# Last tile of a fused mixer kernel: int8 product first, gates multiplied beforehand, VO product and store in two halves of columns

**Profile.** The page is one execution under the profiler, slowest core; times in us unless marked ns, Lnnn a source line. Parts: engine busy times, 40 slices in busy tenths (PEclk is TensorE's granted clock), DMA queues, the critical chain, the costliest instruction groups (busy, mean ns, idle before and its releaser), DMA issues.

```text
span 877.2 us, 14293 instructions
## 1 busy us (share of the span) xinstructions
PE 855.2 (97%) x4189; PEld 424.9 (48%) x4189; DVE 810.5 (92%) x1253; ACT 716.5 (82%) x1175; POOL 684.9 (78%) x653
## 2 busy tenths in 40 slices
PE   3899999999999999999999999999999999999997
PEld 3444544544444445444454454544545445445443
DVE  6999999999999999999999999999999999998862
ACT  6878888888888888888888888888888888888862
POOL 1568878778888778887877878877888787788775
PEclk9999999999999999999999999999999999999999
DMA  9213333333333333333333333333333333332221
GB/s 326 64 40 118 103 102 100 99 108 96 96 108 100 108 97 96 106 102 102 98 99 108 102 91 107 102 108 101 92 107 102 101 102 96 108 90 61 67 62 59
DMA packets 108655, 88.38 MB, mean 101 GB/s; under 512 B 73804, under 2 KB 73816, under 8 KB 108632
## 3 DMA queue, kind: packets, MB, share of 16 engines
q1 hardware_dynamic: 108632, 88.12, 34.5%
HBM read 37.75 MB, written 33.55 MB: 81 GB/s over the span
## 4 chain that ended last, share of the span: by engine, by line
PE 94%; DVE 0%; issue 0%; DVEq 0%
PE VO_ps L358 13%; PE VO_ps L360 13%; PE VO_ps L359 13%; PE F_ps L370 13%; PE R_ps L360 13%; PE R_ps L359 12%; PE R_ps L358 12%; PE XT L296 6%; DVE gate L679 0%; DVE gate L671 0%; DVE x_sb L673 0%; DVEq L222 0%; DVEq L670 0%; DVE bn L638 0%
## 5 line engine op out<-in xcount | busy, mean ns | idle before, releaser
L823 POOL TENSOR_TENSOR gate<-gate 128x512 f32<-128x512 f32 x128 | 162.8, 1272 | 132.7 <-ACT gate L478 132.5
L358 PE MATMUL VO_ps<-wvo_hi,v_hi 128*128 128x512 f16 x512 | 194.1, 379 | 0.6 <-DVE wvo_lo L585 0.6
L358 PE MATMUL R_ps<-wr_hi,r_hi 128*128 128x512 f16 x512 | 194.0, 379 | 0.0
L359 PE MATMUL R_ps<-wr_lo,r_hi 128*128 128x512 f16 x512 | 194.0, 379 | 0.0
L360 PE MATMUL R_ps<-wr_hi,r_lo 128*128 128x512 f16 x512 | 194.0, 379 | 0.0
L359 PE MATMUL VO_ps<-wvo_lo,v_hi 128*128 128x512 f16 x512 | 194.0, 379 | 0.0
L360 PE MATMUL VO_ps<-wvo_hi,v_lo 128*128 128x512 f16 x512 | 194.0, 379 | 0.0
L608 DVE TENSOR_TENSOR_SCAN state<-decay,state,XT 128x512 f32<-128x512 f32 x128 | 163.0, 1273 | 23.6 <-ACT W L437 21.5
L827 POOL TENSOR_TENSOR gate<-gate 128x512 f32<-128x512 f32 x127 | 161.7, 1273 | 18.2
L797 POOL TENSOR_TENSOR r_lo<-r,r_hi 128x512 f16<-128x512 f32 x128 | 148.8, 1162 | 19.1 <-ACT r_hi L442 19.1
L832 POOL TENSOR_TENSOR x_sb<-x_sb,gate 128x512 f32<-128x512 f32 x127 | 161.7, 1273 | 0.3
(11 more groups left out here) (110 smaller groups left out, 1189.1 us busy)
## 6 DMA issues: line engine op xcount, KB each, us to landing
x_sb<-in_L_attn_x_dram SPq DMA_DIRECT2D x128, 256.0 KB, 2.7
out_dram<-x_sb SPq DMA_DIRECT2D x128, 256.0 KB, 2.3
yT<-y SPq DMA_TRANSPOSE x128, 2.5
gate<-in_L_attn_Wo_dram SPq DMA_DIRECT2D x1, 1024.0 KB, 7.3
wv_in<-in_L_attn_Wv_dram SPq DMA_DIRECT2D x1, 1024.0 KB, 9.7
gate<-in_L_attn_Wr_dram SPq DMA_DIRECT2D x1, 1024.0 KB, 11.8
rhs_in<-in_L_ffn_rhs_dram SPq DMA_DIRECT2D x1, 1024.0 KB, 13.8
mixrows<-n_L_attn_time_mix_v_dram SPq DMA_DIRECT2D x1, 2.0 KB
```

The costliest lines, as they stand in the source:

```text
L358: pe.matmul(bank[:, :], hi[:, g, c, cols], w_hi[:, c, :], start=(c == 0), stop=False)
L359: pe.matmul(bank[:, :], hi[:, g, c, cols], w_lo[:, c, :], start=False, stop=False)
L823: pool.tensor_tensor(sf[:, r % 2, :], sf[:, r % 2, :], f1[:, r % 2, :], ALU.mult).then_inc(silu_done, 1)
```

**Starting point.**

- time, median of 3 runs: 879.43 us
- profiled execution: its time / its span: 879.03 us / 877.2 us
- busy: PE / DVE / ACT / POOL: 97% / 92% / 82% / 78%
- chain that ended last: PE 94%
- store of a tile, issue to landing: 256.0 KB, 2.3 us (median of 128)
- granted TensorE clock, mean: 0.998

**Task.**

```python
def reference(x, time_decay, time_mix_v, time_mix_r, Wv, Wr, Wo, rhs):
    xn = layernorm(x)
    # mixer
    d = exp(-exp(time_decay))
    prev[t] = state;  state = xn[t] + state * d          # scan over the tokens
    v_in = xn * time_mix_v + prev * (1 - time_mix_v)
    r_in = xn * time_mix_r + prev * (1 - time_mix_r)
    s = sigmoid(r_in @ Wr.T) * ((v_in @ Wv.T) @ Wo.T)
    # int8 product
    q_lhs, lhs_scale = quantise(xn, per token);  q_rhs, rhs_scale = quantise(rhs, per column)
    f = (q_lhs @ q_rhs) * lhs_scale * rhs_scale
    return x + s * (f * sigmoid(f))
```

**Change tried.** It concerns the last tile. TensorE does its int8 product ahead of R, into a bank of its own (XT_ps[0]), and its VO product in two halves of 256 columns, each 12 matmuls, in two banks. ScalarE does the last tile's sigmoid of f1 in the slot before. VectorE multiplies sf by f1 (GpSimd did that) and the product by sr, ahead of VO; then it does for each half of the columns a multiply from PSUM and the addition to x. The last tile is stored in two halves, each as soon as its addition is done.

```diff
@@ -47,6 +47,7 @@
     NT = B * TB
     SEQ = TB
     GTOK = GT * P
+    HALF = H // 2
     assert HC == GT and TB == RING and H == 512 and GTOK == 512
     GS = TB // GT
 
@@ -138,6 +139,7 @@
         XT_ps = [psum("XT0"), psum("XT1")]
         W_ps = [psum("W0"), psum("W1")]
         tr_ps, tv_ps = W_ps
+        last_banks = [VO_ps, XT_ps[1]]
         v32_ps = Y_ps
         wo_banks = [Y_ps, R_ps, VO_ps, F_ps]
         wr_banks = [R_ps, F_ps, R_ps, F_ps]
@@ -172,6 +174,7 @@
         v_hi_done, r_hi_done, v_lo_done, r_lo_done = sem("v_hi_done"), sem("r_hi_done"), sem("v_lo_done"), sem("r_lo_done")
         R_done, VO_done, F_done = sem("R_done"), sem("VO_done"), sem("F_done")
         sr_done, f1_done, sf_done, p2_done = sem("sr_done"), sem("f1_done"), sem("sf_done"), sem("p2_done")
+        VO_half, last_step, part_out = sem("VO_half"), sem("last_step"), sem("part_out")
         silu_done, prod_done, out_done = sem("silu_done"), sem("prod_done"), sem("out_done")
 
         block = ctx.enter_context(nc.Block())
@@ -260,7 +263,12 @@
                     sp.dma_start(x_sb[:, ring, :], x_rows[bass.ds((u + 15) * P, P), :]).then_inc(x_loaded[ring], 16)
                 if live(u, 4):
                     turn_rows(u, r)
-                if live(u, 0):
+                if ending(u):
+                    for h in range(2):
+                        sp.wait_ge(part_out, h + 1)
+                        sp.dma_start(out_rows[bass.ds(u * P, P), h * HALF:(h + 1) * HALF],
+                                     x_sb[:, r % RING, h * HALF:(h + 1) * HALF]).then_inc(out_stored[r % RING], 16)
+                elif live(u, 0):
                     wait(sp, out_done, u + 1)
                     sp.dma_start(out_rows[bass.ds(u * P, P), :], x_sb[:, r % RING, :]).then_inc(out_stored[r % RING], 16)
 
@@ -268,7 +276,7 @@
             for u in range(-1, NT):
                 slot(u, u % SEQ)
             for ring in range(RING):
-                sp.wait_ge(out_stored[ring], 16 * (NT // RING))
+                sp.wait_ge(out_stored[ring], 16 * (NT // RING) + (16 if ring == RING - 1 else 0))
 
 
         @block.tensor
@@ -349,15 +357,15 @@
                 pe.wait_ge(wvo_ready, 2)
                 multiply_wvo(3)
 
-            def fp32_product(bank, hi, lo, w_hi, w_lo, g, j, hi_done, lo_done, group_end):
+            def fp32_product(bank, hi, lo, w_hi, w_lo, g, j, hi_done, lo_done, group_end, out=slice(0, H)):
                 cols = slice(j * P, (j + 1) * P)
                 for c in range(HC):
                     if j == 0:
                         wait(pe, hi_done, group_end - HC + c + 1)
                         wait(pe, lo_done, group_end - HC + c + 1)
-                    pe.matmul(bank[:, :], hi[:, g, c, cols], w_hi[:, c, :], start=(c == 0), stop=False)
-                    pe.matmul(bank[:, :], hi[:, g, c, cols], w_lo[:, c, :], start=False, stop=False)
-                    last = pe.matmul(bank[:, :], lo[:, g, c, cols], w_hi[:, c, :], start=False, stop=(c == HC - 1))
+                    pe.matmul(bank[:, out], hi[:, g, c, cols], w_hi[:, c, out], start=(c == 0), stop=False)
+                    pe.matmul(bank[:, out], hi[:, g, c, cols], w_lo[:, c, out], start=False, stop=False)
+                    last = pe.matmul(bank[:, out], lo[:, g, c, cols], w_hi[:, c, out], start=False, stop=(c == HC - 1))
                 return last
 
             def int8_product(u, r):
@@ -365,9 +373,11 @@
                     pe.wait_ge(wq_ready, 1)
                     pe.wait_ge(rscale_ready, 1)
                 wait(pe, q_done, u + 2)
-                wait(pe, f1_done, u + 1)
+                if not closing(u):
+                    wait(pe, f1_done, u + 1)
+                bank = XT_ps[0] if closing(u) else F_ps
                 for c in range(HC):
-                    last = pe.matmul(F_ps[:, :], qT[:, (r + 1) % GT, c * P:(c + 1) * P], wq[:, c, :],
+                    last = pe.matmul(bank[:, :], qT[:, (r + 1) % GT, c * P:(c + 1) * P], wq[:, c, :],
                                      start=(c == 0), stop=(c == HC - 1))
                 last.then_inc(F_done, 1)
 
@@ -379,14 +389,19 @@
                     if isinstance(u, int) and u == -1:
                         pe.wait_ge(wr_ready, HC)
                         pe.wait_ge(rinv_ready, 1)
+                    if closing(u):
+                        int8_product(u, r)
                     wait(pe, sr_done, u + 1)
                     fp32_product(R_ps, r_hi, r_lo, wr_hi, wr_lo, g, j, r_hi_done, r_lo_done, group_end).then_inc(R_done, 1)
                     if isinstance(u, int) and u == -1:
                         pe.wait_ge(wvo_ready, HC)
+                    wait(pe, p2_done, u + 1)
                     if closing(u):
-                        int8_product(u, r)
-                    wait(pe, p2_done, u + 1)
-                    fp32_product(VO_ps, v_hi, v_lo, wvo_hi, wvo_lo, g, j, v_hi_done, v_lo_done, group_end).then_inc(VO_done, 1)
+                        for h in range(2):
+                            fp32_product(last_banks[h], v_hi, v_lo, wvo_hi, wvo_lo, g, j, v_hi_done, v_lo_done, group_end,
+                                         slice(h * HALF, (h + 1) * HALF)).then_inc(VO_half, 1)
+                    else:
+                        fp32_product(VO_ps, v_hi, v_lo, wvo_hi, wvo_lo, g, j, v_hi_done, v_lo_done, group_end).then_inc(VO_done, 1)
                 if live(u, 1) and not closing(u):
                     int8_product(u, r)
                 if live(u, 6):
@@ -464,6 +479,11 @@
                 wait(act, yT_done[r % 2], pairs(u, r, 2) * 16 + 16)
                 act.activation(y[:, r % 2, :], xn[:, (g % 2) * GT + j, :], ACT.Copy, scale=linv[:, g, j:j + 1]).then_inc(y_done, 1)
 
+            def sigmoid_f(u, r):
+                wait(act, f1_done, u + 1)
+                wait(act, out_done, u - 1)
+                act.activation(sf[:, r % 2, :], f1[:, r % 2, :], ACT.Sigmoid).then_inc(sf_done, 1)
+
             def receptance(u, r):
                 wait(act, R_done, u + 2)
                 act.activation(sr[:, (r + 1) % 2, :], R_ps[:, :], ACT.Sigmoid, scale=wback[:, 1:2]).then_inc(sr_done, 1)
@@ -472,10 +492,10 @@
                 if live(u, 5):
                     mix_x_r(u, r)
                     mix_x_v(u, r)
-                if live(u, 0):
-                    wait(act, f1_done, u + 1)
-                    wait(act, out_done, u - 1)
-                    act.activation(sf[:, r % 2, :], f1[:, r % 2, :], ACT.Sigmoid).then_inc(sf_done, 1)
+                if live(u, 0) and not ending(u):
+                    sigmoid_f(u, r)
+                if closing(u):
+                    sigmoid_f(u + 1, r + 1)
                 if live(u, 2):
                     integers(u, r)
                 if live(u, 1):
@@ -662,15 +682,26 @@
                     dve.wait_ge(rscale_ready, 1)
                 if ending(u):
                     dve.wait_ge(out_done, u - 1)
-                dve.scalar_tensor_tensor(out=f1[:, r % 2, :], in0=F_ps[:, :], scalar=lscale[:, (r // GT) % GS, r % GT:r % GT + 1],
+                F_bank = XT_ps[0] if ending(u) else F_ps
+                dve.scalar_tensor_tensor(out=f1[:, r % 2, :], in0=F_bank[:, :], scalar=lscale[:, (r // GT) % GS, r % GT:r % GT + 1],
                                          in1=rscale[:, :], op0=ALU.mult, op1=ALU.mult).then_inc(f1_done, 1)
 
             def last_output(u, r):
-                dve.wait_ge(silu_done, u + 1)
-                dve.wait_ge(p2_done, u + 1)
-                dve.tensor_tensor(sf[:, r % 2, :], sf[:, r % 2, :], p2[:, r % 2, :], ALU.mult).then_inc(prod_done, 1)
-                dve.wait_ge(prod_done, u + 1)
-                dve.tensor_tensor(x_sb[:, r % RING, :], x_sb[:, r % RING, :], sf[:, r % 2, :], ALU.add).then_inc(out_done, 1)
+                both, mine = sf[:, r % 2, :], x_sb[:, r % RING, :]
+                dve.wait_ge(sf_done, u + 1)
+                dve.tensor_tensor(both, both, f1[:, r % 2, :], ALU.mult).then_inc(last_step, 1)
+                dve.wait_ge(last_step, 1)
+                dve.wait_ge(sr_done, u + 1)
+                dve.tensor_tensor(both, both, sr[:, r % 2, :], ALU.mult).then_inc(last_step, 1)
+                dve.wait_ge(last_step, 2)
+                dve.wait_ge(out_done, u - 1)
+                for h in range(2):
+                    cols = slice(h * HALF, (h + 1) * HALF)
+                    dve.wait_ge(VO_half, h + 1)
+                    dve.scalar_tensor_tensor(out=p2[:, r % 2, cols], in0=last_banks[h][:, cols], scalar=wback[:, 0:1], in1=both[:, cols],
+                                             op0=ALU.mult, op1=ALU.mult).then_inc(p2_done, 1)
+                    dve.wait_ge(p2_done, u + 1 + h)
+                    dve.tensor_tensor(mine[:, cols], mine[:, cols], p2[:, r % 2, cols], ALU.add).then_inc(part_out, 1)
 
             def gate_v(u, r):
                 wait(dve, sr_done, u + 2)
@@ -699,7 +730,7 @@
                     row_maximum(u, r)
                 if live(u, 5):
```

(2 more changed lines are left out.)

**Predicted.** The prediction took the tail's chain through TensorE's VO product, then VectorE and the store, as the bound. Savings of 1.25 (VectorE) + 0.3 (store) - 0.1 (TensorE) = 1.45 us gave 878.0 us, range 877.3 to 879.0.

**Outcome.** New time over old: 0.9984, so close to no change.

The changed kernel takes 877.92 us (median of 22 runs, 877.48 to 878.28) against 879.38 us (22 runs, 879.04 to 879.66): 1.46 us less, a ratio of 0.9984 with a 95% interval of 0.9977 to 0.999. The forecast was 878.0 us.

The account below looks back on a forecast made before the run.

Parts of the forecast that it names:

- TensorE's work keeps its length: Last tile's VO on TensorE: 24 matmuls of 256 columns at half the 0.216 us pitch, 0.1 us allowed in all.
- an unchanged pitch: Last tile's VO on TensorE: 256-column matmuls still every 0.216 us, costing 2.6 us more, 880.6 us; a slower kernel got 0.03.
- The 128-column float32 transposes: TensorE: about 0.15 us busy each, not a quarter of 0.216; at 0.15 the 24 matmuls cost 1.0 us more, 879.0 us.
- The gates' products are done before VO's second half: Last tile: sigmoid of R to about 870.5 us, multiply behind it to about 871.2, just about when VO's first half ends.
- VectorE behind VO: After VO, two operations on 256 columns, 1.1 us with gaps where 2.36 stood: 1.25 us saved.
- The store: End of the kernel: the last store has half the bytes, estimated 0.3 us off its 2.5 us.

**Why the prediction was right, and which of its terms were off.**

**Main cause.** The kernel is 1.46 us faster because less stands behind the last matmul of the last tile. Before, VectorE did three operations of 512 columns there (multiply, product of the gates, addition), 2.28 us, and then a store of 256 KB took 2.51 us to the end of the span. After, it does two operations of 256 columns, 0.93 us, and the last store of 128 KB takes 2.24 us. Both are counted from the same event near the end, the start of VectorE's scaling of the int8 product of the tile before last (the marker): from there the rest of the span (the tail) is 10.88 us before and 9.48 us after, 1.40 us less. Undoing parts shows what each is worth in this tail, to 0.1 us at best, as spans are read to 0.1 us and there is one profile of each kernel. With the columns and the store whole again, but the gates still multiplied beforehand, it was 10.10 us: the product of the gates moved ahead gives 0.78 us. With only the store whole it was 9.73 us: the halves on TensorE and VectorE give another 0.37 us, and the smaller last store the last 0.25. Counted the other way, with the halves kept and the gates' product put back behind VO, it was 10.02 us, 0.54 us more than the changed kernel.

**TensorE's work keeps its length (right, and better than allowed).** VO of the last tile is 24 float16 matmuls of 256 columns after, 12 of 512 before. The prediction feared that twice as many matmuls on half the columns would not come twice as fast, allowed 0.1 us for it and named an unchanged pitch as the strongest way to a slower kernel. The matmuls of 256 columns came every 0.11 us against 0.216 us at 512. The last one ended 6.03 us behind the marker, and in the kernel before 6.00 (ends of matmuls are modelled). When GpSimd's addition for the tile before last was cut to one column (the rest of it left out), so that VectorE was free in time, the last multiply from VO started 6.08 us behind the marker, and in the kernel before 6.09. So the cost was 0.04 us at most. The Trainium skill gives, in "TensorE: Matmul & The Clock Gate" under Back-to-back issue gap, the gap of a single warm matmul as N / 2.4 + 2.5 ns, which by an estimate is 109 ns at 256 columns and 216 ns at 512; the trace, with a granted clock of 1.0, has these two distances. The same section of the Trainium skill says that this formula counts too much for a stream of weight loads and matmuls and puts such a stream at about 131 ns at 512 columns. The trace differs: its matmuls are such a stream, each with its own weight load, and came every 216 ns; the measurement decides. The 128-column float32 transposes, from which the prediction drew its doubt, were no guide to a float16 matmul.

**The gates' products are done before VO's second half (right), but not by the end of its first.** The prediction placed their end at 871.2 us on the scale of the kernel before. It was 872.00 us on a scale that lies 0.70 us later, so 871.3. The prediction put this at about the end of VO's first half; that half ended at 871.74 us, and the multiply that reads it started at 872.04, right behind the product of gates. The products fit only because the int8 product went ahead of R. With that product put back between R and VO, and ScalarE's sigmoid of it behind it, the last multiply started 1.4 us later and the kernel took 879.34 us, as before the change. With both int8 products in one PSUM bank TensorE stood still for 0.94 us until VectorE had read the bank, and the kernel took 879.06 us. So on the order hangs nearly the whole gain, and on the bank some 0.97 of the 1.40 us of tail. The order and the bank without the other parts were not run. In the kernel before, GpSimd's product of sigmoid and int8 result ended at 873.06 us, before VectorE's multiply from VO at 873.16, so an earlier one should bring nothing there; that is argued, not shown. That VectorE took this product over from GpSimd was not undone by itself either.

**VectorE behind VO (right in what is left there, wrong in what VectorE waits for).** The prediction said that VectorE waits for VO's second half, that 1.1 us then follow and that 1.25 us are saved. The two operations took 0.93 us from start to end, so 1.35 us were saved there. But VectorE was not waiting: the chain that ended last runs from R through ScalarE's sigmoid and then along VectorE, and not through VO. VectorE came to the second half 0.22 us late (6.31 us behind the marker where 6.09 were needed), which the sum did not have. Its first addition took 0.85 us in place of 0.42, beside an addition of GpSimd for the tile before. With GpSimd's addition cut to one column the same operation took 0.43 us, the last multiply started 0.23 us earlier and the tail fell by 0.27 us, to 9.21. This is the term that was missing: an operation on another engine, with no semaphore between the two, that lengthened one on the path.

**The store (right).** The prediction estimated 0.3 us for half the bytes, without a row for it. The end of the last addition lies 2.51 us from the end of the span before and 2.24 us after; with the store whole again it was 2.48. From issue to landing the last store took 2.0 us at 256 KB and 1.7 at 128 KB. The Trainium skill, in "DMA: Bandwidth & Descriptors" under Anatomy of one DMA, describes a transfer as about 2.0 us fixed plus bytes / 436e9, fitted to DMAs that GpSimd issues, where here SyncE issues them; by an estimate from it 131,072 bytes less are 0.30 us less. The trace agrees in the part that goes with the bytes, 0.24 to 0.32 us. It differs in the fixed part: 1.7 us less another 0.3 leave about 1.4 us from issue to landing, an estimate from these two stores.

**The sum.** Predicted: 1.25 (VectorE) + 0.3 (store) - 0.1 (TensorE) = 1.45 us. Measured in the traces: 1.35 (VectorE) - 0.22 (the last multiply starts later) + 0.27 (store) = 1.40 us, and 1.46 us in the medians. That the forecast came so close is partly luck, as errors met: the operations were 0.10 us shorter than counted and TensorE cost 0.04 us at most in place of 0.1, and the lateness, which was not in the sum, took 0.22 back. The interval of the measured ratio allows 0.9 to 2.0 us, so the medians alone could not tell these terms apart.

**What to carry to other kernels.**

At the end of a kernel ask what stands behind the last matmul, and move whatever does not need it (here a product of two gates) ahead of it; then cut the rest, and the store, in pieces so that only the last piece is exposed. A cut in two gave 0.62 us here and the move 0.78. The move needed the inputs of the moved work to be ready earlier, by another order of products and a bank of its own: without the order nearly all of both was lost. When two engines work at once near the end, look whether a short operation grows beside the other engine's: that is time on the path which no wait shows.

**What the runs showed of the hardware that was not expected.**

An operation of VectorE with both inputs in SBUF stood still while one of GpSimd, also from SBUF to SBUF, ran. It is seen in the distance from GpSimd's end to VectorE's end:

| VectorE operation | columns | its time, alone / here | its end behind GpSimd's end |
|---|---|---|---|
| changed kernel, first addition | 256 | 0.42 / 0.85 | 873.41 - 873.13 = 0.28 |
| gates' product put back behind VO: that product | 256 | 0.42 / 0.68 | 873.84 - 873.55 = 0.29 |
| changed kernel, first product of gates | 512 | 0.69 / 1.00 | 870.33 - 869.78 = 0.55 |
| int8 product put back between R and VO: first product of gates | 512 | 0.69 / 1.17 | 871.96 - 871.41 = 0.55 |
| both int8 products in one bank: first product of gates | 512 | 0.69 / 1.32 | 871.77 - 871.23 = 0.54 |

Whenever it had started, it ended a fixed time behind GpSimd. This time goes with its columns: it is close to what the columns alone take, 0.26 and 0.53 us (0.42 and 0.69 less the 0.16 us of a one-column operation, an estimate). So it is as if it did its elements only once GpSimd was through.

It also goes the other way. GpSimd's operations took 1.53 and 1.60 us in place of 1.27 when such an operation of VectorE was under way as they started, and they ended a fixed time behind it: 871.45 - 870.33 = 1.12 us and 873.13 - 872.00 = 1.13 us in the changed kernel. Wherever two such operations met in the tails of the eight profiles, the one that came second waited. The multiplies that read VO from PSUM, with one input in SBUF, kept their 0.48 us beside GpSimd (872.04 to 872.52 in the changed kernel, inside GpSimd's 871.53 to 873.13). The Trainium skill states this in "SBUF — State Buffer" under SBUF: two separate sides: the port pair of the two engines is an exclusive lock, taken by a VectorE operation "with two SBUF inputs (only against a GpSimd op that reads SBUF)", and whichever starts first holds it for the whole instruction while the other waits. The trace agrees, with the numbers above.

The start of a kernel moved by more than the change was worth. The start of VectorE's scaling of the int8 product of the tile before last lay between 865.88 and 867.78 us in the eight profiles, and a transposition in the fill between 26.01 and 27.94 us, but the stretch between the two was 839.84 to 839.88 us in all of them. So the scatter comes from the first 28 us. The first matmul, which waits for a small load, does not explain it: it started at 5.23 us in the changed kernel and at 5.28 with GpSimd's addition cut to one column, and the transposition at 27.15 and at 26.44. Which wait does is open. Spans of single profiles could not have shown a step of 0.3 us; the starts of operations counted from that scaling do.
